# Experts: high and low rows as one moving operand, halves added on VectorE, low down weights on GpSimd

**Trace summary.** One profiled execution on the slowest core, in us unless ns is written; L12 is line 12 of the kernel. 1 busy time (PEld: TensorE's weight loads), 2 busy tenths in 40 slices (PEclk: granted clock), 3 DMA queues, 4 the chain that ended last, 5 costly groups with the idle time before them and its releaser, 6 DMA issues. The chain is left out here.

```text
span 3334.9 us, 61560 instructions
## 1 busy us (share of the span) xinstructions
PE 3063.9 (92%) x22897; PEld 2472.5 (74%) x22897; DVE 2314.5 (69%) x4413; ACT 1598.0 (48%) x3648; POOL 805.0 (24%) x1000
## 2 busy tenths in 40 slices
PE   7999999997899699999999769889899889999999
PEld 5666666664888588888888646657576678888888
DVE  4655665564666588888888566868686767777776
ACT  3323333332221455555555336656575655555555
POOL 1221122121445211111111143432323012222222
PEclk9999999998999799999999979999999989999999
DMA  6324233321021677777777521311120032222222
GB/s 260 127 98 148 105 127 104 112 102 39 20 58 40 205 244 242 242 243 240 243 246 248 216 77 58 93 60 56 30 70 7 35 116 79 70 74 73 73 71 70
DMA packets 145099, 401.95 MB, mean 121 GB/s; under 512 B 39200, under 2 KB 48032, under 8 KB 131952
## 3 DMA queue, kind: packets, MB, share of 16 engines
q1 hardware_dynamic: 106448, 323.37, 28.6%
q0 software_dynamic: 18976, 50.45, 5.1%
q10 hardware_dynamic: 19456, 25.18, 2.2%
HBM read 344.16 MB, written 54.76 MB: 120 GB/s over the span
## 5 line engine op out<-in xcount | busy, mean ns | idle before, releaser
L1463 POOL DMA_INDIRECT xg<-normed_rows,idx x128 | 127.8, 998 | 643.3 <-PE psum L1545 589.5
L2631 POOL TENSOR_TENSOR mixf<-act 128x256 f32<-128x256 f32 x128 | 143.7, 1122 | 496.7 <-DVE act L2892 496.7
L174 POOL TENSOR_SCALAR ve<-mv 128x1 f32<-128x1 f32 x112 | 34.9, 312 | 841.6 <-DVE mv L780 575.0
L1560 PE MATMUL psum<-xT_hi,wgu_hi 128*128 128x192 f32 (+1 forms) x1536 | 228.4, 271 | 2.4 <-DVE xT_lo L1605 2.4
L1560 PE MATMUL psum<-xT_lo,wgu_hi 128*128 128x192 f32 (+1 forms) x1536 | 223.3, 268 | 0.0
L1560 PE MATMUL psum<-xT_hi,wgu_lo 128*128 128x192 f32 (+1 forms) x1536 | 222.5, 267 | 0.0
L1599 DVE TENSOR_TENSOR wgu_lo<-wgu,wgu_hi 128x1408 fp32r<-128x1408 f32 x128 | 202.6, 1624 | 22.9 <-ACT wgu_hi L1487 22.7
L1560 PEld LDWEIGHTS psum<-xT_hi,wgu_hi 128*128 128x128 f32 (+1 forms) x1536 | 190.6, 182 | 27.0 <-ACT wgu_hi L1487 21.6
L1500 ACT ACTIVATE eth<-psum 128x192 f32<-128x192 f32 (+1 forms) x192 | 63.4, 330 | 301.0 <-PE psum L1560 301.0
L2002 ACT ACTIVATE scratch<-psum,smin 128x512 f32<-128x512 f32 x256 | 173.9, 686 | 62.5 <-DVE smin L2392 60.3
L1560 PEld LDWEIGHTS psum<-xT_lo,wgu_hi 128*128 128x128 f32 (+1 forms) x1536 | 190.8, 183 | 0.0
(11 more groups left out here) (427 smaller groups left out, 8665.0 us busy)
## 6 DMA issues: line engine op xcount, KB each, us to landing
wgu<-in_w_gu_dram SPq DMA_DIRECT2D x64, 1408.0 KB, 6.1
w_slot<-w_split SPq DMA_DIRECT2D x21, 2048.0 KB, 8.8
wd<-in_w_d_dram SPq DMA_DIRECT2D x64, 512.0 KB, 8.7
w_raw<-in_w_dram SPq DMA_DIRECT2D x128, 256.0 KB, 2.6
expert_out<-yo ACTq DMA_DIRECT2D x64, 256.0 KB, 5.2
w_slot<-w_split SPq DMA_DIRECT2D x28, 512.0 KB, 5.1
wd<-in_w_d_dram SPq DMA_DIRECT2D x64, 192.0 KB, 9.1
w_split<-w_slot SPq DMA_DIRECT2D x4, 2048.0 KB, 9.5
```

Of the source, the lines that this page charges most:

```text
L1463: pool.indirect_dma_start(out=xg[b][0:w, t, :], out_offset=None, in_=rows, in_offset=bass.IndirectOffsetOnAxis(ap=idx[b][0:w, t:t + 1], ax ...
L1560: ins = pe.matmul(bank(2 + m)[0:w, gu * CAP:(gu + 1) * CAP], wgu2[b][wp][:, gu, kc, m0:m0 + w], xT2[b][xp][:, kc, :], start=(i == 0 and kc ...
L2631: pool.tensor_tensor(mixf[:, g % LAG, :], act2[:, g % LAG, 0, :], act2[:, g % LAG, 1, :], ALU.add).then_inc(sy["f_mix"], 1)
```

**Timings so far.**

| | before |
|---|---|
| median of 3 runs | 3338.87 us (3336.57 to 3339.21) |
| the profiled execution | 3336.63 us, span 3334.9 us |
| gate and up products, first to last start | 1122.7 to 1895.1 us |
| one expert, steady (down product at 1401.01 and at 1413.11 us) | 12.10 us |
| 1220 to 1500 us (280 us): PE busy | 280.00 us |
| the same: VectorE, ScalarE, GpSimd busy | 228.26, 156.25, 44.89 us |
| the same: granted TensorE clock | 1.00 |
| low down weights on VectorE, mean of one (1024 and 512 columns) | 1225 and 681 ns |

**Computes.**

```python
E, M, _ = Wg.shape            # 64, 352; width H = 512, capacity C = 192
buf = jnp.zeros((E * C, H), x.dtype).at[slot].set(x[tok]).reshape(E, C, H)
g = jnp.einsum('ech,emh->ecm', buf, Wg)
u = jnp.einsum('ech,emh->ecm', buf, Wu)
out = jnp.einsum('ecm,ehm->ech', jax.nn.silu(g) * u, Wd).reshape(E * C, H)
yk = out[slot].reshape(T, K, H)
y = jnp.sum(yk * topk_w[..., None].astype(yk.dtype), axis=1)
```

**Patch.** Each block of high weights now moves high and low rows in one product of 384 columns, into the two halves of a bank of its own for gate and for up (first two blocks; the last block keeps three products of 192 columns). The product with the low weights is added to the first half. VectorE adds the halves by a reduction into SBUF tiles, from which tanh and activation read. The rows' tile holds both parts side by side, the transposes are ordered by tile of rows and those of the second tile turn 64 rows. The low part of the down weights is computed on GpSimd, both pieces at once, after the gather in its loop.

```diff
-        xT2 = parts("xT", [P, KC, CAP])
+        xT2 = [sb(f"xT{b}", [P, KC, 2, CAP], F32R) for b in range(2)]
+        esum = [sb(f"esum{gu}", [P, NM - 1, CAP]) for gu in range(2)]
...
+        def sums(m, gu):
+            return (bank(1 + 2 * m + gu), 0) if m < NM - 1 else (bank(7), gu * CAP)
...
+            def lo_down(e, b, q):
+                pool.wait_ge(sy["wd_hi"], e + 1)
+                pool.tensor_tensor(wd2[b][1][:, 0:NM - 1, :], wd[q][:, 0:NM - 1, :],
+                                   wd2[b][0][:, 0:NM - 1, :].bitcast(F32), ALU.subtract)
+                pool.tensor_tensor(wd2[b][1][0:tail, NM - 1, :], wd[q][0:tail, NM - 1, :],
+                                   wd2[b][0][0:tail, NM - 1, :].bitcast(F32), ALU.subtract).then_inc(sy["wd_lo"], 1)
+
             def step(e, n, b, first, q):
                 if e is not E - 1:
                     gather(e + 1, n + b, 1 - b, first and b == 0)
+                    lo_down(e + 1, 1 - b, (q + 1) % 4)
...
+                    if m < NM - 1:
+                        act.wait_ge(sy["egsum_ready"], e * (NM - 1) + (m + 1))
+                        gate = esum[0][0:w, m, :]
...
+                    pe.wait_ge(sy["eusum_ready"], (e - 1) * (NM - 1) + 1)
+                for t, (c0, w) in enumerate(C_TILES):
+                    for kc in range(KC):
+                        ins = pe.transpose(turned(t)[:, kc // 2, kc % 2, :], xg[b][0:w, t, kc * P:(kc + 1) * P], ident[0:w, 0:w])
...
+                        if m < NM - 1:
+                            for kc in range(KC):
+                                pe.matmul(to[0:w, 0:2 * CAP], wgu2[b][0][:, gu, kc, m0:m0 + w],
+                                          xT2[b][:, kc, :, :].rearrange("p i t -> p (i t)"),
+                                          start=(kc == 0), stop=False, skip_group_check=True)
+                            if m == 0:
                                 pe.wait_ge(sy["wgu_lo"], e * 2 + (gu + 1))
                             for kc in range(KC):
+                                ins = pe.matmul(to[0:w, 0:CAP], wgu2[b][1][:, gu, kc, m0:m0 + w],
+                                                xT2[b][:, kc, 0, :], start=False, stop=(kc == KC - 1),
+                                                skip_group_check=True)
...
+                    if m < NM - 1:
+                        gate, up = esum[0][0:w, m, :], esum[1][0:w, m, :]
+                        dve.wait_ge(sy["egu_psum"], at)
+                        for gu in range(2):
+                            both = sums(m, gu)[0][0:w, 0:2 * CAP].rearrange("p (i t) -> p t i", i=2)
+                            dve.tensor_reduce(esum[gu][0:w, m, :], both, AX.X, ALU.add
+                                              ).then_inc(sy[("egsum_ready", "eusum_ready")[gu]], 1)
+                        dve.wait_ge(sy["eusum_ready"], e * (NM - 1) + (m + 1))
...
                     dve.scalar_tensor_tensor(out=act[0:w, m, :], in0=th[0:w, m, :], scalar=1.0,
-                                             in1=g[0:w, 0:CAP], op0=ALU.add, op1=ALU.mult
+                                             in1=gate, op0=ALU.add, op1=ALU.mult
                                              ).then_inc(sy["egate_ready"], 1)
...
-                    if more and m < 2:
-                        lo_down(e + 1, 1 - b, m, (q + 1) % 4)
```

More of the change, by code:

```diff
@@ L1415, in turned, with rows_of @@
         def turned(t):
-            return bank(t)[:, :].rearrange("p (c t) -> p c t", c=2)[:, :, 0:CAP]
+            if t == 0:
+                return bank(0)[:, :].rearrange("p (h c t) -> p h c t", h=2, c=2)
+            return const["bank_pair"](1)[:, :, 2 * CAP:D].rearrange(
+                "p h (c t) -> p h c t", c=2)
+        def rows_of(b, part, t):
+            c0, w = C_TILES[t]
+            return xT2[b][:, :, part, c0:c0 + w].rearrange("p (h c) t -> p h c t", h=2)
+        def sums(m, gu):
+            return (bank(1 + 2 * m + gu), 0) if m < NM - 1 else (bank(7), gu * CAP)
         @block.sync
@@ L1470, in step @@
                     gather(e + 1, n + b, 1 - b, first and b == 0)
+                    lo_down(e + 1, 1 - b, (q + 1) % 4)
             gather(0, 0, 0, True)
+            lo_down(0, 0, 0)
             quads(pool, step)
@@ L1480, in xT_copy @@
                 for t in range(2):
-                    ins = act.activation(xT2[b][0][:, 2 * t:2 * t + 2, :], turned(t), ACT.Copy)
+                    ins = act.activation(rows_of(b, 0, t), turned(t), ACT.Copy)
                 ins.then_inc(sy["exT_hi"], 1)
@@ L1496, in step @@
                 for m, (m0, w) in enumerate(M_CHUNKS):
-                    act.wait_ge(sy["egu_psum"], e * NM + (m + 1))
+                    if m < NM - 1:
+                        act.wait_ge(sy["egsum_ready"], e * (NM - 1) + (m + 1))
+                        gate = esum[0][0:w, m, :]
+                    else:
+                        act.wait_ge(sy["egu_psum"], e * NM + (m + 1))
+                        gate = sums(m, 0)[0][0:w, 0:CAP]
                     if not (first and b == 0):
                         act.wait_ge(sy["egate_ready"], e * NM + (m + 1 - NM))
-                    act.activation(th[0:w, m, :], bank(2 + m)[0:w, 0:CAP], ACT.Tanh, scale=0.5
-                                   ).then_inc(sy["etanh_ready"], 1)
+                    act.activation(th[0:w, m, :], gate, ACT.Tanh, scale=0.5).then_inc(sy["etanh_ready"], 1)
                     if more and m == 0:
@@ L1553, in step @@
                     for gu in range(2):
[L1554 to L1557, removed]
+                        to, at = sums(m, gu)
+                        if m == 0:
+                            pe.wait_ge(sy["wgu_hi"], e * 2 + (gu + 1))
+                        if m < NM - 1:
[3 more added lines that the diff above has]
+                                          start=(kc == 0), stop=False, skip_group_check=True)
+                            if m == 0:
                                 pe.wait_ge(sy["wgu_lo"], e * 2 + (gu + 1))
                             for kc in range(KC):
-                                ins = pe.matmul(bank(2 + m)[0:w, gu * CAP:(gu + 1) * CAP],
-                                                wgu2[b][wp][:, gu, kc, m0:m0 + w], xT2[b][xp][:, kc, :],
-                                                start=(i == 0 and kc == 0), stop=(i == 2 and kc == KC - 1))
+                                ins = pe.matmul(to[0:w, 0:CAP], wgu2[b][1][:, gu, kc, m0:m0 + w],
+                                                xT2[b][:, kc, 0, :], start=False, stop=(kc == KC - 1),
+                                                skip_group_check=True)
+                        else:
+                            for i, (wp, xp) in enumerate(PRODUCTS):
+                                for kc in range(KC):
+                                    ins = pe.matmul(to[0:w, at:at + CAP], wgu2[b][wp][:, gu, kc, m0:m0 + w],
+                                                    xT2[b][:, kc, xp, :], start=(i == 0 and kc == 0),
+                                                    stop=(i == 2 and kc == KC - 1))
                     ins.then_inc(sy["egu_psum"], 1)
@@ L1604, in xT_lo @@
                 for t in range(2):
-                    ins = dve.tensor_tensor(xT2[b][1][:, 2 * t:2 * t + 2, :], turned(t),
-                                            xT2[b][0][:, 2 * t:2 * t + 2, :].bitcast(F32), ALU.subtract)
+                    ins = dve.tensor_tensor(rows_of(b, 1, t), turned(t), rows_of(b, 0, t).bitcast(F32), ALU.subtract)
                 ins.then_inc(sy["exT_lo"], 1)
[L1609 to L1618, removed]
             def step(e, n, b, first, q):
@@ L1628, in step @@
                 for m, (m0, w) in enumerate(M_CHUNKS):
-                    g, hi, lo = bank(2 + m), aT2[b][0][0:w, m, :], aT2[b][1][0:w, m, :]
+                    hi, lo = aT2[b][0][0:w, m, :], aT2[b][1][0:w, m, :]
                     at = e * NM + (m + 1)
+                    if m < NM - 1:
[6 more added lines that the diff above has]
+                        dve.wait_ge(sy["eusum_ready"], e * (NM - 1) + (m + 1))
+                    else:
+                        gate, up = (sums(m, gu)[0][0:w, gu * CAP:(gu + 1) * CAP] for gu in range(2))
                     dve.wait_ge(sy["etanh_ready"], at)
                     dve.scalar_tensor_tensor(out=act[0:w, m, :], in0=th[0:w, m, :], scalar=1.0,
-                                             in1=g[0:w, 0:CAP], op0=ALU.add, op1=ALU.mult
+                                             in1=gate, op0=ALU.add, op1=ALU.mult
                                              ).then_inc(sy["egate_ready"], 1)
                     dve.wait_ge(sy["egate_ready"], at)
-                    dve.tensor_tensor(act[0:w, m, :], act[0:w, m, :], g[0:w, CAP:2 * CAP], ALU.mult
+                    dve.tensor_tensor(act[0:w, m, :], act[0:w, m, :], up, ALU.mult
                                       ).then_inc(sy["eup_ready"], 1)
@@ L1650, in _ @@
                 lo_gu(0, 0, gu)
-            for part in range(2):
```

(1 more changed line is left out.)

**Effect.** Change in run time: +2.9%.

The change made the kernel slower: 3435.18 us median of 4 runs (3433.58 to 3438.61) against 3337.72 us for the kernel before beside it, a ratio of 1.0292 (95% interval 1.028 to 1.0304), or about 97 us.

The account below looks back on a forecast made before the run. TensorE was taken to set the pace of the expert stage at 12.10 us an expert. The terms +1.05 - 0.6 = +0.45 us an expert, times 63 about +28 us, gave 3367 us, range 3298 to 3430.

Parts of the forecast that it names:

- TensorE's gain: Expert stage, TensorE: sixteen pairs of products at 0.222 us become 384-column products at 0.185 us, saving about 0.6 us an expert.
- The balance on VectorE: Expert stage, VectorE: loses 1.91 us of subtractions, gains 2.2 us of reductions an expert, nearly using up 0.3 us slack.
- GpSimd against VectorE: Second block of an expert: GpSimd's subtraction slows VectorE's activation operations reading SBUF, up to 2.2 us, counted as 1.05 us.

**Why the prediction was wrong.**

The direction, slower, was right, and so was the place: VectorE's activation operations, held up by GpSimd's subtraction. The size was not: 3367 us, at most 3430, was forecast and 3435.18 measured. The step that failed is what GpSimd's subtraction would cost VectorE: 1.05 us an expert was counted, half of an upper figure of 2.2 us, and 2.16 us was paid.

- **TensorE's gain** (forecast: 0.6 us an expert, from an estimate of 0.185 us for a product of 384 columns; the shorter transposes might add a little). The straight line between products of 192 and 512 columns, from which it comes, gives 0.19 us by the forecast's own figures; 0.183 was measured. The sum held: with all but 8 columns of GpSimd's subtraction left out, the period of an expert fell from 12.10 to 11.51 us. That it came out so close is in part luck, as two parts of it were off and cancelled. Gate and up together take 6.83 us instead of 7.58, 0.75 us less. The transposes cost 0.14 us more, not less: 0.93 us from the first of them to the first down product, against 0.79 before, with a gap of 0.17 us on the weight load ahead of those of 64 rows.
- **The balance on VectorE** (forecast: 2.2 us of reductions for 1.91 us of subtractions, which would nearly use up a slack of 0.3 us). The slack is there before: the last low activation ended at 1400.93 us and the product for it began at 1401.24. The balance held: a reduction takes 0.55 us, and with nothing hindering VectorE the last low activation came 0.17 us before TensorE's product for it.
- **GpSimd against VectorE** (forecast: a GpSimd addition of 256 columns had cost a VectorE operation 0.36 us, so six times the columns up to 2.2 us an expert; half of it counted, since reductions and copies should pass unhurt). The place was as forecast: ScalarE finished the high down weights at 1404.06 us, GpSimd began at 1404.14, and VectorE was in the second block from 1404.05 to 1408.79, with both activation operations reading from SBUF. The term was mis-sized: it was 2.16 us, twice what was counted, and the period with it is 13.60 us (first products at 1412.50 and 1426.10) instead of 11.51, 2.09 us more. The loss does not go by GpSimd's columns or by VectorE's mix of work: in each of the 63 experts in which GpSimd subtracts for the next one, the second block's two activation operations, both operands in SBUF, began beside one of GpSimd's pieces and stood until it ended, ending themselves 0.20 to 0.23 us after it. In the expert shown the second block's first activation operation met the first piece 1.04 us after its start, with 1.34 us of it left, and lost 1.19; the second met the second piece with 1.11 us left and lost 0.97. The rows of the last stage that the forecast scaled up say the same: GpSimd's addition, 1.12 us long from 3042.12 us, had 0.50 us left when VectorE's subtraction began at 3042.74, and that took 1.05 us instead of 0.69, so it lost 0.36. In all three the loss is what was left, less 0.14 or 0.15 us. The 128 subtractions of its line (L2902) took 1035 to 1056 ns, the 128 of L2897, of the same size and not begun beside the addition, 680 to 687. That six times 0.36 us is also 2.16 is luck. And the forecast's range left out its own upper figure: 2.2 us less 0.6 an expert would have been about 3440 us, above the 3430 at which it ended. The reductions passed, as forecast, and the trace of before has both kinds with an operand in PSUM: beside a GpSimd subtraction of 1024 columns (2051.80 to 2054.17 us) a reduction (`smin`, from 2052.50) took 1.21 us, with a median of 1218 ns over all 128, and a copy out of PSUM (`scratch`, from 2051.90) took 0.68, with a median of 680. Copies within SBUF were not tested by the changed kernel, where none fell beside the subtraction in the steady stretch; in the kernel before with only the move to GpSimd they were held, the second block's taking 0.57 us instead of 0.26.

The main cause of the measured outcome is therefore GpSimd's subtraction holding up VectorE: with all but 8 columns of that subtraction left out and all else as changed the kernel took 3305.76 us, 129 us less than with it and 31 us less than before. The change's own idea on TensorE is worth those 31 us, but only if someone does the low down weights for nothing. With them back on VectorE in their old places the kernel took 3415.06 us, because the reductions have used up the room they had: TensorE waited 78.0 us for low activations there, and 0.4 us before; and moved to GpSimd without the wider products it took 3375.93 us.

The other readings fit. In the expert stage the held operations ended 0.1 to 0.2 us after GpSimd's instruction, whose first piece kept its 2.38 us, and operations with an operand in PSUM kept their 0.35 us beside it. Had the forecast charged what is left of each of GpSimd's pieces in full, it would have counted 1.34 and 1.11 us in the trace, where 1.19 and 0.97 were lost. In the changed kernel, with half of the reductions beside GpSimd, their mean was 551 ns, and 550 ns without the subtraction.

**What to carry to other kernels.**

Moving an elementwise operation to an idle GpSimd is not free for VectorE: look at what VectorE does in that stretch, and where it reads two operands from SBUF or copies within SBUF, charge it the whole rest of the GpSimd instruction, not a share: beside GpSimd's subtraction 1.19 of 1.34 and 0.97 of 1.11 us were lost here by operations with two operands, and 0.31 of 0.45 us by a copy. Moving sums out of PSUM into SBUF can create that conflict where there was none: the same operations kept 0.35 us beside GpSimd with the sums in PSUM. And when TensorE is sped up in a stage where another engine feeds it with 0.3 us of slack, count the added work in that chain against the slack, not against the feeder's total idle time.

**What the hardware showed that was not expected.**

A copy from SBUF to SBUF on VectorE was held as well, with a single operand: mean 493 ns instead of 260 in the kernel with only the move to GpSimd, over first blocks, where it kept 0.26 us in the expert shown, and second blocks, where it was held (0.57 us there). Beside the indirect gathers that GpSimd issues, both were seen. Without GpSimd's subtraction a copy that began at 1403.41 us, 0.62 us into a gather (1402.79 to 1403.82), took 0.48 us and ended 0.07 us after it; in the changed kernel a copy that began at 1408.13 us, 0.10 us into a gather (1408.03 to 1409.00), took its 0.26 us. What makes the difference was not tried.

Transposing 64 rows instead of 128 in half of them did not shorten the group of eight transposes, whose distance to the next product grew from 0.79 to 0.93 us; why the gap of 0.17 us stands there was not tried.
